# Attention over 16 heads: where the maximum entries stand among the scores of a group

## The diff under test

In a group, TensorE computed: the regular maximum entry, the next group's scores, the ninth entry or the tail's entry where there is one, then `weighted`. Now it computes the ninth entry or the tail's entry, the scores, the regular entry, then `weighted`. ScalarE took the regular entry's Relu ahead of the exponential of the next group, and now takes it after the exponential; the ninth entry's Relu is now ahead of the exponential. VectorE reduced the regular entry ahead of the denominator's addition, and now after it. The row sums, the spread, the tail's key projection and the projection of q stood after the scores (and after the ninth entry); they now stand right after the regular entry. The key projection of i = 0 stays first in its group. No instruction is added or taken away.

```diff
--- before.py
+++ after.py
@@ -928,14 +928,14 @@
     if n == 2 * BODY_GROUPS * SPANS:
         return n
     if b < CHUNKS and i > 0:
-        return 8 * b + (i - 1 if i < 5 else i)
+        return 8 * b + (i - 1 if i < 4 else i)
     return None
 
 
 def entry_extra(n):
 
     b, i = divmod(n, 8)
-    return 8 * b + 4 if b < CHUNKS and i == 4 else None
+    return 8 * b + 3 if b < CHUNKS and i == 4 else None
 
 
 def pass_of(e, head):
@@ -982,12 +982,12 @@
             b, i = divmod(n, 8)
             if i == 0 and b < CHUNKS:
                 keys(p, b + 1)
-            entry(p + 1, entry_first(n))
-            if n == GROUPS - 4 and p + 1 < PAIRS:
-                keys(p + 1, 0)
             entry(p + 1, entry_extra(n))
             if i == 2 and 4 <= b < CHUNKS and p + 1 < PAIRS:
                 event(("tail", p + 1, b - 4), vector=1)
+            if n == GROUPS - 4 and p + 1 < PAIRS:
+                keys(p + 1, 0)
+            entry(p + 1, entry_first(n))
             if n == 26 and p + 1 < PAIRS:
                 event(("last", p + 1), scalar=1)
             if n == 6 and p > 0:
@@ -1217,16 +1217,16 @@
                     b, i = divmod(n, 8)
                     if i == 0 and b < CHUNKS:
                         project(p, b + 1)
-                    find_max(p + 1, entry_first(n))
+                    find_max(p + 1, entry_extra(n))
+                    if i == 2 and 4 <= b < CHUNKS and p + 1 < PAIRS:
+                        find_last(p + 1, b - 4)
                     if n == GROUPS - 4 and p + 1 < PAIRS:
                         project(p + 1, 0)
                     if n + 1 < GROUPS:
                         scores(p, n + 1)
                     elif p + 1 < PAIRS:
                         scores(p + 1, 0)
-                    find_max(p + 1, entry_extra(n))
-                    if i == 2 and 4 <= b < CHUNKS and p + 1 < PAIRS:
-                        find_last(p + 1, b - 4)
+                    find_max(p + 1, entry_first(n))
                     if n == 26 and p + 1 < PAIRS:
                         project_last(p + 1)
                     if n == 6 and p > 0:
@@ -1291,7 +1291,7 @@
                     b, i = divmod(n, 8)
                     if i == 0 and b < CHUNKS:
                         round_keys(p, b + 1)
-                    keep_rise(p + 1, entry_first(n))
+                    keep_rise(p + 1, entry_extra(n))
                     if n == GROUPS - 4 and p + 1 < PAIRS:
                         round_keys(p + 1, 0)
                     if p > 0 and n < HALVES:
@@ -1300,7 +1300,7 @@
                         exp(p, n + 1)
                     elif p + 1 < PAIRS:
                         exp(p + 1, 0)
-                    keep_rise(p + 1, entry_extra(n))
+                    keep_rise(p + 1, entry_first(n))
                     if n == 26 and p + 1 < PAIRS:
                         round_last(p + 1)
                     if n == 46 and p + 2 < PAIRS:
@@ -1379,17 +1379,17 @@
             for p in range(PAIRS):
                 for n in range(GROUPS):
                     b, i = divmod(n, 8)
-                    larger(p + 1, entry_first(n))
+                    larger(p + 1, entry_extra(n))
+                    if i == 2 and 4 <= b < CHUNKS and p + 1 < PAIRS:
+                        reduce_last(p + 1, b - 4)
                     gather(p, n)
                     if i == 0 and b < CHUNKS:
                         split_keys(p, b + 1)
+                    if n == GROUPS - 4 and p + 1 < PAIRS:
+                        split_keys(p + 1, 0)
+                    larger(p + 1, entry_first(n))
                     if n == GROUPS - 6 and p + 1 < PAIRS:
                         shift_by(p + 1)
-                    if n == GROUPS - 4 and p + 1 < PAIRS:
-                        split_keys(p + 1, 0)
-                    larger(p + 1, entry_extra(n))
-                    if i == 2 and 4 <= b < CHUNKS and p + 1 < PAIRS:
-                        reduce_last(p + 1, b - 4)
                     if n == 6 and p > 0:
                         take_sums(p - 1)
                     if 7 <= n < 11 and p > 0:
```

## What the kernel has to compute

```python
# layer 1 attention of the reference; x is (1, 1024, 128), context (1, 6404, 128), 16 heads of 64
xn = _layernorm(x, ln_gamma, ln_beta)
q = (xn @ w_q).reshape(B, SQ, NUM_HEADS, DIM_HEAD)
kv = context @ w_kv
k, v = jnp.split(kv, 2, axis=-1)
...
scores = jnp.einsum('bqhd,bkhd->bhqk', q * SCALE, k)
attn = jax.nn.softmax(scores, axis=-1)
out = jnp.einsum('bhqk,bkhd->bqhd', attn, v).reshape(B, SQ, INNER)
out = out @ w_out + b_out
return out * jnp.tanh(gate[0])
...
x = x + _L0_xattn_ref(ctx_1024, ctx_1024, _layernorm(x, axis=-1), ...)
x = x + _L0_ffn_ref(_layernorm(x, axis=-1), ...)
x = x + _L1_xattn_ref(_layernorm(x, axis=-1), ctx_1024, ...)
x = x + _L1_ffn_ref(_layernorm(x, axis=-1), ...)
```

## Where the time went without the edit

| | |
|---|---|
| time, median of 3 runs | 2658.53 us (2658.01 to 2659.15) |
| the profiled execution: its time, its span | 2658.1 us, 2656.4 us |
| granted clock of TensorE, mean of the span | 0.974 |
| TensorE busy | 2494.7 us (94%) |
| VectorE busy | 1610.2 us (61%) |
| ScalarE busy | 1553.4 us (58%) |
| GpSimd busy | 1068.1 us (40%) |
| exponential, ScalarE L1251, x816 | 835.6 us, mean 1024 ns |
| Relu of the maximum, ScalarE L1261, x672 | 402.1 us, mean 598 ns |
| maximum's reduction, VectorE L1328, x672 | 464.2 us, mean 691 ns |

### One profiled run, no edit

How to read it: one execution, slowest core, us unless ns; L and a number is a source line. 1 busy time by engine, 2 the same in 40 slices (tenths; PEclk the granted TensorE clock), 3 DMA queues, 4 the chain that set the end, 5 groups by cost and what they waited for, 6 DMA issues and landing times. The chain is left out here.

```text
span 2656.4 us, 37445 instructions
## 1 busy us (share of the span) xinstructions
PE 2494.7 (94%) x12584; PEld 1163.9 (44%) x12584; DVE 1610.2 (61%) x2920; ACT 1553.4 (58%) x2001; POOL 1068.1 (40%) x925
## 2 busy tenths in 40 slices
PE   5899794999999999999999999999999999999996
PEld 3566594333444444444444444444444444443334
DVE  7533425786666766666666666666766666665443
ACT  0243331445777677767767676777676767765551
POOL 0000015101444444544444444444444444457880
PEclk8999897999999999999999999999999999999997
DMA  1000110342000000000000000000000000000002
GB/s 63 0 0 0 42 40 26 147 174 92 13 16 11 17 21 13 15 13 25 13 15 21 13 15 17 21 13 15 13 25 13 12 16 24 14 15 24 17 7 79
DMA packets 81743, 74.88 MB, mean 28 GB/s; under 512 B 4857, under 2 KB 65049, under 8 KB 81185
## 3 DMA queue, kind: packets, MB, share of 16 engines
q1 hardware_dynamic: 81568, 72.67, 8.1%
HBM read 41.71 MB, written 30.95 MB: 27 GB/s over the span
## 5 line engine op out<-in xcount | busy, mean ns | idle before, releaser
L1095 POOL TENSOR_TENSOR den<-den,p_ring 128x416 f32<-128x416 f32 (+1 forms) x800 | 979.6, 1225 | 934.6 <-ACT p_ring L1251 934.6
L1251 ACT ACTIVATE p_ring<-banks_d 128x1024 f32<-128x1024 f32 (+1 forms) x816 | 835.6, 1024 | 190.2 <-PE banks_d L1116 124.4
L1130 PE MATMUL banks_d<-p_ring,v 128*64 128x512 f32 (+1 forms) x3264 | 880.2, 617 | 4.5 <-ACT o_raw L1285 4.4
L1328 DVE CUSTOM_DVE_ANT_0 rise<-banks_d,rise 128x512 f32<-128x512 f32 x672 | 464.2, 691 | 473.9 <-PE banks_d L1153 473.9
L1351 DVE TENSOR_TENSOR den<-den,p_ring 128x608 f32<-128x608 f32 (+1 forms) x800 | 641.2, 803 | 126.8 <-ACT p_ring L1251 126.4
L1261 ACT ACTIVATE rise<-banks_d 128x512 f32<-128x512 f32 x672 | 402.1, 598 | 328.8 <-PE banks_d L1153 328.8
L1116 PE MATMUL banks_d<-q,kk 64*128 64x512 f32 x3264 | 540.4, 405 | 0.0
L1153 PEld LDWEIGHTS banks_d<-ahead,q 64*128 64x128 f32 x1344 | 129.1, 183 | 544.1 <-issue 420.6
L1153 PE MATMUL banks_d<-ahead,q 64*128 64x512 f32 x1344 | 338.8, 493 | 26.7 <-DVE maxbuf L1328 15.5
L1116 PEld LDWEIGHTS banks_d<-q,kk 64*128 64x128 f32 x3264 | 293.1, 185 | 134.9 <-issue 98.5
L1116 PE MATMUL banks_d<-q,kl 64*128 64x512 f32 x1632 | 329.1, 393 | 0.0
(11 more groups left out here) (219 smaller groups left out, 1871.3 us busy)
## 6 DMA issues: line engine op xcount, KB each, us to landing
v_scratch<-v_stage SPq DMA_DIRECT2D x100, 256.0 KB, 2.0
v<-v_scratch SPq DMA_DIRECT2D x96, 256.0 KB
o_scratch<-o_raw SPq DMA_DIRECT2D x8, 512.0 KB, 3.9
o_all<-o_scratch SPq DMA_DIRECT2D x8, 512.0 KB, 7.4
up<-in_c_fc SPq DMA_DIRECT2D x8, 256.0 KB, 2.7
down<-in_c_proj SPq DMA_DIRECT2D x8, 256.0 KB, 3.0
ctxT<-in_ctxT SPq DMA_DIRECT2D x1, 1602.0 KB, 10.8
ctxT<-in_ctxT SPq DMA_DIRECT2D x1, 1600.0 KB, 7.4
```

Of the source, the lines that this page charges most:

```text
L1095: pool.tensor_tensor(acc, acc, new, ALU.add).then_inc(den_pool, 1)
L1130: last = pe.matmul(o_banks[rows, h, :], v[0:keys, ci % VRING, t % 4, rows], p_ring[0:keys, G % RING, head * BANK:(head + 1) * BANK], start ...
L1251: act.activation(p_ring[0:keys, G % RING, :].rearrange("p (b n) -> p b n", b=2), s_banks[0:keys, 2 * h:2 * h + 2, :], ACT.Exp, scale=scale ...
L1328: dve.tensor_tensor_reduce(out=rise[:, head, :], in0=aux[:, head, :], in1=rise[:, head, :], scale=1.0, scalar=-3.0e38, op0=ALU.add, op1=AL ...
```

## Measured

The kernel now needs 4.2% more time.

The changed kernel took 2771.18 us, the median of 4 runs (2766.07 to 2774.68), against 2658.27 us for the kernel before (2655.27 to 2659.15). The ratio is 1.0425, with a 95% interval of 1.0407 to 1.0444: slower by 112.9 us. The profiled execution has a span of 2764.4 us at a mean granted clock of 0.973, against 2656.4 us at 0.974.

What follows compares the result with a forecast made beforehand. TensorE was taken to set the pace, its waits for the two shared banks deciding. New waits of about 104 us and 28 us made 132 us, giving about 2790 us, range 2730 to 2845 us.

Steps and rivals of the forecast that it cites:

- the mechanism: Two shared banks, held by a Relu behind the exponential, come free at about 2.03 us; TensorE would be ready at 1.55 us.
- TensorE sets the pace: Second attention: TensorE is busy 291.97 of 300 us, ScalarE only 211.93 us, so TensorE's waits for the shared banks count.
- The pairing itself: Ninth entry, tail's entry and key projection, behind the weighted product: 0.48 us wait, 217 times, about 104 us.
- The sums, the spread, q and the tail's keys: Right behind the regular entry, 25 times: wait about 1.5 us where it was some 0.4 us, 28 us more.
- The wait between two entries of a group stays: TensorE's 0.18 us idle between the two entries of one group stays, as scores still lie between them.
- the first term: Waits right behind the weighted product: about 0.48 us, 217 times, about 104 us.
- the rare events: Row sums, spread, tail's keys and q, right behind the regular entry: 25 times in all, 28 us more.
- The strongest case for a faster kernel: ScalarE and VectorE drain the entry within the weighted product, 140 waits of 0.18 us go; about 2622 us, faster chance 0.06.

## Afterwards

### Why the prediction was right

The prediction said 2790 us (2730 to 2845) and slower with a chance of 0.90; the kernel took 2771.18 us. The direction and the mechanism held. One term of the sum was too large and one was left out, each by some 11 to 13 us, and a third was slightly too small.

The main cause: the Relu that reads the maximum entry out of the two shared PSUM banks stands behind the next group's exponential on ScalarE, while the work that needs those banks next now stands just behind the weighted product on TensorE. With only ScalarE's order put back, the changed kernel took 2673.88 us, so this pairing costs 97.3 of the 112.9 us. The rest is what TensorE's and VectorE's new orders cost by themselves.

- TensorE sets the pace, so that only its waits count: held. It was busy 291.97 of 300 us before and 276.42 of 300 us after, at full clock both times, while regular groups kept their period of 2.13 to 2.14 us.
- The pairing itself. The banks come free 2.03 us after the last score matmuls begin, and TensorE is ready at 1.55 us, a wait of 0.48 us: the mechanism held and the size was a little too large. Measured were 2.00 us (1513.77 to 1515.77) against 1.56 us (0.55 us to the start of the weighted product and 1.01 us for it), 0.44 us. The release came 0.06 us after the Relu's end and not 0.08. That 1.55 came so close is in part luck: its estimate for the entry, 0.21 us, had no row behind it and measured 0.32 us (1514.00 to 1514.32), and its 0.33 us for the scores measured 0.23 us (1513.77 to 1514.00). With 0.43 to 0.44 us in 211 waits this term is 91 us in place of 104. The count was 217; the six key projections two groups behind q had no such wait, since the entry ahead of them had itself waited for VectorE to finish q, and the exponential was over by then.
- The sums, the spread, q and the tail's keys, now right behind the regular entry, cost 28 us more, as 1.5 us of wait in place of 0.4: held, a little too small. The waits are 1.4 us and were 0.2 us (9.6 and 1.3 us in 7 times for the tail's keys). Their groups grew by 1.22, 1.25, 1.21 and 1.20 us, 30.5 us in 25 times.
- What was missed is time given back. The group after the spread took 0.48 us less, that after q 0.71 us less, and the second group of a pair 0.64 us less. In the first two an entry at the start of the group had waited for VectorE, and its new place behind the scores covered that: both keep the gain with ScalarE's or with VectorE's order put back, and with ScalarE's new order alone in the kernel before they don't have it (2.60 and 3.66 us). In the second group of a pair the weighted product had waited for ScalarE's copy of the pair's output, which stood behind the regular entry's Relu. The Relu is now behind the copy, and ScalarE's new order alone, in the kernel before, brings this group to 2.13 us too. Six groups of each kind give about 11 us back.
- The wait between two entries of a group stays: held. It was 0.18 us and is 0.19 us, 84 and 56 times, now for the regular entry behind the ninth or the tail's.
- The sum is then 91 + 30.5 - 11 = 110.5 us, and two pair starts at half clock add 2.6 us, against 112.9 us measured. The forecast was 19 us too long: 13 us in the first term and 11 us of time given back, less 2.5 us in the rare events and 2.6 us of clock.
- The strongest case for a faster kernel was that both engines empty the banks within the weighted product. With the Relu put ahead again they do, in 1.14 us of the 1.34 us there are, and the kernel still took 2673.88 us, slower than before. The gain that case counted on, the waits of 0.18 us inside a group, doesn't come with it: two entries in one group have only the scores between them, in either order. The events right behind the regular entry then cost some 20 us, against the 11 us given back.
- VectorE's new order was left out of the sum, and in the changed kernel it is free: with that order alone put back the kernel took 2768.9 us. With the Relu ahead of the exponential it no longer is quite: the reduction, behind VectorE's addition, then ends last, and most groups with a ninth entry take 2.88 us in place of 2.82 us, some 5 us in all.
- The waits don't feed each other. With the Relu ahead of the exponential only in the groups before the ninth entry's, the kernel took 2739.0 us, 32.2 us less than the changed one; 84 times 0.43 us would be 36 us. Of the gap of 4 us, the six groups where VectorE is late behind its reciprocals explain 1.9 us (6 times 0.31), and in the profiled execution four pair starts at half clock, where the changed kernel had two, are 2.8 us.

### What to carry to other kernels

When one engine fills a buffer and others empty it, write down for each use how long the emptying engine's queue takes from the fill to the release, and what the filling engine has to do until the next fill: here 2.00 us against 1.56 us, and 0.44 us lost each time. A copy that frees a contended buffer goes ahead of a longer operation whose result isn't needed until later; with one line of ScalarE's order put back, 97 us of 113 went away. An order on one engine and an order on another are to be judged together: the exponential ahead of the copy cost 24% with the old order of TensorE and 3.6% with the new one (2771.18 us against 2673.88 us).

### What the runs showed of the hardware

TensorE's clock fell in places where its busy time shows no gap. In the changed kernel two of the starts of pairs 1 to 6 took 4.99 and 5.01 us in place of 3.72 us. There TensorE was busy throughout, and the windows of it just before, during and after are:

```profile
1158.70:1161.30 2.60, 2.60 (x14) 0.97 (x12) 0.93 (x2) 1.06 (x2) 1.67 (x1) 0.98 0.00 0
1161.40:1164.20 2.80, 2.80 (x9) 1.88 (x7) 1.00 (x2) 1.19 (x4) 0.83 (x1) 0.50 0.31 94
1165.30:1167.40 2.10, 2.10 (x13) 0.85 (x11) 0.48 (x1) 1.61 (x3) 0.84 (x1) 1.00 0.00 0
```

The clock was at the 1.2 GHz level for some 3 us, and at 2.4 GHz before and after. What came before it were the weighted products of a tile with only 4 keys (4*64 in the timeline). All six starts have those, and in the kernel before all six took 3.72 us. In the profiled executions of the four variants one to three of the six took 4.98 to 5.02 us. Why some are hit is left open.

VectorE and GpSimd stretch each other when both add up the denominator. From the timeline of the changed kernel, an addition of GpSimd with VectorE idle, and one that starts 0.04 us behind VectorE's:

```profile
1505.63 1.07 POOL L1095 TENSOR_TENSOR den<-den,p_ring 128x416 f32<-128x416 f32 x1 [2.22 <-ACT p_ring L1251]
...
1513.12 0.79 DVE L1351 TENSOR_TENSOR den<-den,p_ring 128x608 f32<-128x608 f32 x1
1513.16 1.69 POOL L1095 TENSOR_TENSOR den<-den,p_ring 128x416 f32<-128x416 f32 x1 [0.44 <-ACT p_ring L1251]
```

The second takes 1.69 us in place of 1.07. As VectorE's addition now more often coincides with GpSimd's, the mean of the latter rose from 1225 to 1424 ns, and that of the former from 803 to 937 ns. In the changed kernel VectorE and GpSimd are both done before TensorE needs them, so this cost no time. The page Trainium Architecture — The Big Picture of the Trainium skill, section "What this means for kernel authors", says that these two engines share a port pair under an exclusive lock; the trace agrees, as the later addition grows by 0.62 us while the earlier keeps its 0.79 us.
